# Attention over edges: where two engines load the block numbers of a loop turn

### Which function is being tuned?

```python
# nodes (6250,128); row = src, col = dst of each edge
Q = (nodes @ wq + bq).reshape(n, H, DK)
K = (nodes @ wk + bk).reshape(n, H, DK)
V = (nodes @ wv + bv).reshape(n, H, DK)
Qr = Q[row]
ef = (edge_attr @ we + be).reshape(-1, H, DK)
scores = ((Qr * K[col]).sum(-1) + (Qr * ef).sum(-1)) / sqrt(DK)
es = exp(scores)
denom = segment_sum(es, row, num_segments=n)
msg = (es / (denom[row] + 1e-8))[..., None] * V[col]
out = segment_sum(msg, row, num_segments=n).reshape(n, -1) @ wo + bo
```

### What was edited?

In the loop of `steps`, the eight block numbers are no longer loaded before the first operation of the turn, but at the first call of an operation that takes them. For TensorE that is `query` in the turn's first quarter, behind `pick_values`, `sums` and `turn`; for VectorE it is `add_first` in the first quarter, behind `onehots` and `score`. The number of loads and the registers' values stay the same, as do the parts ahead of the loop and behind it.

```diff
             with eng.Fori(1, quads) as i:
                 g0 = eng.snap(i * R)
-                if block_op:
+                loaded = []
+
+                def block(x):
                     n = back[block_op]
-                    b = blocks_of(engine, g0 - n)
+                    if not loaded:
+                        loaded.extend(blocks_of(engine, g0 - n))
+                    return loaded[x + n]
                 for q in range(R):
-                    one(g0, i, q, (lambda x: b[x + n]) if block_op else None, lambda x: True)
+                    one(g0, i, q, block, lambda x: True)
```

### Where does the old version spend its time?

One profiled execution on the slowest core, in us unless ns is written; L12 is line 12 of the kernel. 1 busy time (PEld: TensorE's weight loads), 2 busy tenths in 40 slices (PEclk: granted clock), 3 DMA queues, 4 the chain that ended last, 5 costly groups with the idle time before them and its releaser, 6 DMA issues.

```text
span 4265.8 us, 87384 instructions
## 1 busy us (share of the span) xinstructions
PE 3650.9 (86%) x23947; PEld 2566.0 (60%) x23948; DVE 2603.1 (61%) x5756; ACT 1610.7 (38%) x4192; POOL 3032.4 (71%) x2981
## 2 busy tenths in 40 slices
PE   5557777139999999999998699999999999999994
PEld 3234444014454554544544488888888888888883
DVE  8999999021131131311312588888888888888887
ACT  0046676020010010100101466666666666666661
POOL 3157888777777777777777577777777777777771
PEclk8989999569999999999999799999999999999997
DMA  9625556349989999899898366666666666666662
GB/s 366 236 90 208 179 208 214 124 158 328 356 300 357 330 323 357 301 356 357 298 357 291 98 179 179 178 177 177 178 177 178 177 179 179 175 179 178 179 179 51
DMA packets 496863, 969.12 MB, mean 227 GB/s; under 512 B 279879, under 2 KB 297235, under 8 KB 494888
## 3 DMA queue, kind: packets, MB, share of 16 engines
q1 hardware_dynamic: 346872, 630.29, 44.8%
q0 software_dynamic: 118768, 243.12, 19.2%
q10 hardware_dynamic: 31168, 95.09, 6.8%
HBM read 767.81 MB, written 200.41 MB: 227 GB/s over the span
## 4 chain that ended last, share of the span: by engine, by line
POOL 43%; PE 29%; issue 17%; DVE 3%; DMA 2%; ACT 1%; DVEq 0%; POOLq 0%; ACTq 0%; SPq 0%
POOL records L1032 37%; PE ps L1812 7%; PE ps L1830 6%; PE ps L1816 6%; POOL kv L1751 5%; PE ps L1805 3%; PE ps L1822 2%; PE ps L1785 1%; PE ps L1783 1%; DMA kv<-kv_table,rec 1%; PE ps L1440 1%; PE ps L1794 1%; POOL recs L1014 0%; DVE kq L1995 0%; DMA records<-recs,pos 0%
## 5 line engine op out<-in xcount | busy, mean ns | idle before, releaser
L1032 POOL DMA_INDIRECT records<-recs,pos x1562 | 1627.7, 1042 | 479.6 <-issue 470.7
L1751 POOL DMA_INDIRECT kv<-kv_table,rec x1314 | 1313.1, 999 | 469.4 <-issue 422.4
L1154 PE MATMUL ps<-adj,mh 128*128 128x500 f16 (+1 forms) x6370 | 1308.3, 366 | 8.4 <-DVE mh L1305 7.8
L1154 PEld LDWEIGHTS ps<-adj,mh 128*128 128x128 f16 x6370 | 619.5, 97 | 676.2 <-DVE mh L1305 7.6
L1326 DVE TENSOR_TENSOR adj<-adj,quarter 128x128 f16<-128x128 f16 (+25 forms) x305 | 46.1, 210 | 773.2 <-DMA adj<-adj_full 765.3
L1816 PE MATMUL ps<-we,at 128*128 128x256 f32 x1616 | 466.0, 380 | 0.0
L1192 ACT ACTIVATE sc<-sc 128x1 f32<-128x1 f32 x6 | 1.2, 203 | 1216.0 <-DVE sc L1274 973.4
L1830 PE MATMUL ps<-msg,ohf 128*128 128x136 f32 x3232 | 449.1, 282 | 6.5 <-DVE msg L2002 6.5
L1812 PE MATMUL ps<-qn,oht 128*128 x3232 | 445.7, 281 | 3.5 <-ACT at L1879 1.2
L1812 PEld LDWEIGHTS ps<-qn,oht 128*128 128x128 f32 x3232 | 392.7, 192 | 45.4 <-issue 44.4
L1830 PEld LDWEIGHTS ps<-msg,ohf 128*128 128x128 f32 x3232 | 404.9, 191 | 7.7 <-DVE h L2020 7.4
(11 more groups left out here) (327 smaller groups left out, 5078.1 us busy)
## 6 DMA issues: line engine op xcount, KB each, us to landing
adj<-adj_full SPq DMA_DIRECT2D x420, 875.0 KB, 6.3
x1t<-kv_table SPq DMA_DIRECT2D x303, 256.0 KB
adj_full<-blk SPq DMA_DIRECT2D x12, 6125.0 KB
records<-deg ACTq DMA_DIRECT2D x1, 56576.0 KB, 172.4
rec<-records SPq DMA_DIRECT2D x404, 136.0 KB
records<-recs,pos POOLq DMA_INDIRECT x1562
recs<-in_edge_attr ACTq DMA_DIRECT2D x18, 1344.0 KB, 13.4
kv<-kv_table,rec POOLq DMA_INDIRECT x1314
```

The lines of the kernel that those rows point to most:

```text
L1032: G.indirect_dma_start(out=k.rec_d, out_offset=bass.IndirectOffsetOnAxis(ap=k.pos[:, at:at + 1], axis=0), in_=k.recs[:, q, j, :], in_offse ...
L1154: last = mm(bank, mh[:, part, hi, :], adj[:, c, x * width:(x + 1) * width], start=(hi == 0 and part == 0), stop=True, skip_group_check=True)
L1751: G.indirect_dma_start(out=kv[:, q, j, :], out_offset=None, in_=k.kv_d, in_offset=bass.IndirectOffsetOnAxis(ap=rec[:, q, j, RD:RD + 1].bit ...
```

### How long did it take before?

| what | value |
| --- | --- |
| median of 3 runs | 4265.24 us (4264.31 to 4267.34) |
| profiled execution's own time | 4267.55 us |
| its span in the trace | 4265.8 us |
| TensorE matmuls busy | 3650.9 us, 86% |
| GpSimd busy | 3032.4 us, 71% |
| VectorE busy | 2603.1 us, 61% |
| ScalarE busy | 1610.7 us, 38% |

### What happened to the run time?

Slower: a run takes 3.6% more time than it did.

The kernel became slower by 3.6%: 4420.93 us (median of 8 runs) against 4265.34 us, ratio 1.0362 with a 95% interval of 1.0351 to 1.0374. The forecast was 4237 us.

The account below looks back on a forecast made before the run. The prediction took TensorE to bound the attention loop, with a 0.53 us hole a turn at the loop head. About half, 0.28 us a turn over 100 turns, would go: 4265 - 28 = 4237 us, range 4213 to 4268 us.

Parts of the forecast that it names:

- TensorE sets the pace, and its idle time stands at the loop head: In the attention loop TensorE is the bound, 481.75 of 500 us busy; 0.53 us a turn idle before L1805.
- Each part of the split hole hides behind queued work, so about 28 us are gained: Branch and arithmetic stay at the head, loads move later; about half the hole is saved, 0.28 us a turn.
- The ceiling is 53 us, and GpSimd, with 0.86 us a turn left, is a looser cap: TensorE's head hole over 100 turns caps the gain at 53 us; GpSimd's gathers leave 75 of 1500 us.
- The way to the other side: the hole moves between transposes and queries, 0.1 us a turn: A load holds its engine until drained, delaying scores, messages, gathers: about 4275 us; chance of slower by over 0.2%: 0.12.
- VectorE's share only helps: VectorE's earlier one-hots, after its 0.71 us a turn head hole, help only where TensorE waits for it, 5.0 us.

### Why was the prediction wrong?

The main cause: TensorE's one load instruction takes 1.93 us, and the change moved it from a place where it ran beside 1.66 us of queued matmuls to one where 0.5 us were queued and where it stands behind semaphore waits that had passed beside it before. TensorE's idle time grew from 0.63 to 1.83 us a turn, by 1.20 us; the lower clock that came with the longer gaps added 16.86 - 16.49 = 0.37 us of matmul time a turn. Their sum is the 1.57 us by which a turn grew, and over 100 turns it agrees with the measured 156 us. With TensorE's load moved alone the kernel took 4420.96 us, the same as with the whole change; with the load in its new place but cut to 0.85 us it took 4288.74 us.

- *TensorE sets the pace, and its idle time stands at the loop head.* The place was read rightly, but the 0.53 us was taken for the cost of the load, when it was what stuck out of a load of 1.93 us. The load's own row, with its duration and start, was in the trace of before. Nor was TensorE the only bound, as the third step below shows.
- *Each part of the split hole hides behind queued work, so about 28 us are gained.* This step failed. The branch and arithmetic at the head cost nothing visible afterwards, but nearly the whole hole had been the load, and cover is a matter of place. At the head, TensorE's sequencer had just issued the long matmuls of the last queries. In the new place it had issued six short transposes, after it had waited for their inputs. With the load just ahead of that wait, one operation earlier, 0.90 us a turn was exposed and the kernel took 4288.86 us.
- *The ceiling is 53 us, and GpSimd, with 0.86 us a turn left, is a looser cap.* This failed too. The 0.86 us came from the shortest gather, 0.95 us. Gathers last 0.999 us on average, and with 0.30 us between them 1137 of them fill 1477 of the 1500 us; that leaves 23 us, or 0.26 us a turn, a tighter cap than the 0.53 us hole, as long as the gathers keep their length. With the load at the head cut from 1.93 to 0.85 us the hole vanished, and the kernel took 4258.92 us, only 7 us less. The gathers' idle time beyond 0.30 us each stayed at 23 us in 1500 us, and TensorE stood before later weight loads instead.
- *The way to the other side: the hole moves between transposes and queries, 0.1 us a turn.* The place was right and the size was missed by a factor of fifteen, 1.57 us. The mechanism named with it, a load that holds the engine until it is drained, isn't what the traces show: the load took 1.93 us with 1.66 us queued and with 0.5 us queued.
- *VectorE's share only helps.* It does not. With VectorE's load moved alone the kernel took 4288.67 us, 24 us more than before: the hole at its head goes, but 0.31 us stands before its first add, ahead of the messages that the gathers wait for. The gathers' idle time beyond 0.30 us each rose from 23.4 to 53.8 us in 1500 us, and it fell back from 54.3 to 23.1 us when, with TensorE's short load late, VectorE's load was put back at the head. Beside the full gap on TensorE, VectorE's share costs nothing.

A load of eight numbers from an aligned address took 0.60 us, the loads of one number on SyncE 0.27 us. The Trainium skill (DMA: Bandwidth & Descriptors, Latency and other measured facts) gives `tensor_load` a floor of about 600 ns; the aligned loads of eight agree, those of one lie below it, and TensorE's 1.93 us, from an address 8 bytes off, is three times as much.

The Trainium skill (Advanced Engine Details and Errata, Engine Queue Depths) lists TensorE's queue as 64 deep. In the trace of before the sequencer ran 1.66 us of matmuls ahead at the loop head, which fits such a queue; no run here shows the depth of 64 itself. What the change lost was work to put in that queue.

### What carries over to other kernels?

Before a register load is moved, read its own duration from the trace, and the work still queued on its engine when it starts; the gap beside it is only the difference. Put a long load ahead of the semaphore waits of the next operation and behind long matmuls, not behind short transposes; of the three places tried here the loop head was the best. Before a hole on one engine is called the ceiling of a gain, count the next engine's work with its mean duration and the least gap between its instructions, not with its shortest one. Where a load takes much longer than others of its size, look at its start address first: one group earlier made it 0.85 us instead of 1.93.

### What did the runs show of the hardware?

- A load of eight registers took 0.60 us from an address 16 bytes aligned within the tile, on VectorE and on TensorE. From one that is 8 bytes off it took 1.86 us on VectorE and 1.93 us on TensorE; twelve registers from an aligned address took 0.85 us.
- Gaps of 1.8 us in each turn of 18.7 us, with TensorE busy for 451 of 500 us, were enough for the granted clock to drop to 0.50 in some stretches, 0.98 on average. With gaps of 0.60, 0.72 or 0.90 us a turn it stayed at 1.00.
- Indirect gathers on GpSimd were never less than 0.3 us apart, before and after the change. With that, 1137 gathers of 0.999 us filled 1477 of 1500 us, though the profile calls GpSimd busy for 1136 us of them.
- The profile put 144.8 us of the new hole down to VectorE's scores, though it was the load. With VectorE's load back at the head the profile still named the scores, with 144.9 us; with TensorE's load cut to 0.85 us at the same place the hole fell from 146.9 to 62.0 us.
